# One weight transfer, a bias spread by a product, a reordered start and a last product in four parts

## The edit

The three transfers of weights, projection and broadcast biases become one transfer of all weights (197 KB) ahead of everything on ScalarE's queue and one of a single row of biases, which a product with a column of ones spreads over the partitions. On VectorE the statistics of batch 1 go between the two sets of dots of batch 0, those of batch 3 behind the g parts of batch 2, and `column_exponents(1)` ahead of the first attention. On ScalarE `relu_centred(1)` goes ahead of `column_exponentials(0)`, and in turn 3 `keep_turned` ahead of `relu_centred`. GpSimd adds the biases of batches 0 and 1 earlier. Four warming products are dropped. x of batch 3 is loaded behind adjacency 2. The last batch's second half is multiplied, projected and finished in three parts of 2, 1 and 1 blocks of 128 nodes, instead of one product and two projections, each part in a bank of its own. In what the diff leaves out, the waits follow the new names.

```diff
@@ -36,7 +36,7 @@
     x_d = x.rearrange("b (p t) f -> b p (t f)", t=T)
     out_d = out.rearrange("b (p t) f -> b p (t f)", t=T)
-    last_parts = (slice(0, HT), slice(HT, HT + HT // 2), slice(HT + HT // 2, T))
+    last_parts = (slice(0, HT), slice(HT, T - 2), slice(T - 2, T - 1), slice(T - 1, T))
     def at(op, b, *args):
         if 0 <= b < B:
@@ -112,12 +112,13 @@
         hr_sb = sb("hr_sb", [P, F])
         hs_sb = sb("hs_sb", [P, 1])
-        proj_sb = sb("proj_sb", [P, F + 2 + T])
-        w0t_sb, a_sb, ba_sb = proj_sb[:, 0:F], proj_sb[:, F:F + 2], proj_sb[:, F + 2:F + 2 + T]
+        weights_sb = sb("weights_sb", [P, 3 * F + 2 + T])
+        w0t_sb, w0_sb, w1t_sb = (weights_sb[:, F * i:F * (i + 1)] for i in range(3))
+        a_sb, ba_sb = weights_sb[:, 3 * F:3 * F + 2], weights_sb[:, 3 * F + 2:3 * F + 2 + T]
+        row_sb = sb("row_sb", [1, 2 * F + 1])
+        one_sb = sb("one_sb", [1, P])
         rows_sb = sb("rows_sb", [P, 2 * F + 1])
         bw_sb, b1_sb, al_sb = rows_sb[:, 0:F], rows_sb[:, F:2 * F], rows_sb[:, 2 * F:2 * F + 1]
-        weights_sb = sb("weights_sb", [P, 2 * F])
-        w0_sb, w1t_sb = weights_sb[:, 0:F], weights_sb[:, F:2 * F]
         b1r_sb = sb("b1r_sb", [P, 2, F])
         b1h_sb = sb("b1h_sb", [P, 2, F], BF16)
         b1p_sb = sb("b1p_sb", [P, HT, F], BF16)
...
@@ -167,6 +168,14 @@
         r_done, hs_done, turned, s_done = sem("r_done"), sem("hs_done"), sem("turned"), sem("s_done")
         q_done, gt_done, y_done = sem("q_done"), sem("gt_done"), sem("y_done")
+
+        gt_last = (GT[:, 0, :], GT[:, 1, :], Q, S)
+        y_last = (Y[:, 0, :], Y[:, 1, :], R, WA[:].rearrange("p i f -> p (i f)"))
+
+        def of_last(banks, i):
+
+            t = last_parts[i]
+            return banks[i][:, 0:F * (t.stop - t.start)]
         block = ctx.enter_context(nc.Block())
@@ -194,14 +203,12 @@
             load_x(1)
             for c in range(1, CHUNKS):
                 load_chunk(0, c)
-            sp.dma_start(rows_sb[:], rows.broadcast_to((P, 2 * F + 1))).then_inc(rows_in, 16)
-            sp.dma_start(weights_sb[:], weights).then_inc(weights_in, 16)
             for c in range(CHUNKS - 1):
                 load_chunk(1, c)
             load_x(2)
-            load_x(3)
             load_chunk(1, CHUNKS - 1)
             load_adj(2)
+            load_x(3)
             for b in range(3, B):
                 at(load_x, b + 1)
                 load_adj(b)
...
@@ -296,19 +303,19 @@
             pool.wait_ge(root_ready, 1)
             variance1(0)
             e_parts(0)
+            pool.wait_ge(rows_ready, 1)
+            add_bias(0, 0)
             variance1(1)
+            add_bias(0, 1)
             e_parts(1)
-            pool.wait_ge(rows_in, 16)
             pool.wait_ge(g_ready, 1)
-            add_bias(0, 0)
-            add_bias(0, 1)
+            add_bias(1, 0)
+            add_bias(1, 1)
             set_up_bias()
             root2(0, 0)
-            add_bias(1, 0)
             root2(0, 1)
             lower_part(0, 0)
             variance1(2)
-            add_bias(1, 1)
             lower_part(0, 1)
             e_parts(2)
             add_bias(2, 0)
...
@@ -476,24 +483,23 @@
             dve.wait_ge(wa_done, 1)
             dots(0, 0)
             row_exponents(0)
+            stats1(1)
             dots(0, 1)
             column_exponents(0)
             column_weights(0)
-            stats1(1)
             dots(1, 0)
             row_exponents(1)
             g_parts(0)
             dots(1, 1)
+            column_exponents(1)
             add_attention(0, 0)
             stats2(0, 0)
             moments2(0, 0)
-            column_exponents(1)
             column_weights(1)
             add_attention(0, 1)
             stats2(0, 1)
             moments2(0, 1)
             stats1(2)
-            stats1(3)
             g_parts(1)
             dots(2, 0)
@@ -503,16 +509,17 @@
             column_exponents(2)
             column_weights(2)
             g_parts(2)
+            stats1(3)
+            scale_negative(0, 0, half(0))
+            attend(2)
             dots(3, 0)
-            attend(2)
             row_exponents(3)
             dots(3, 1)
             column_exponents(3)
-            scale_negative(0, 0, half(0))
+            add_positive(0, 0, half(0), y[:, half(0), :])
             column_weights(3)
-            add_positive(0, 0, half(0), y[:, half(0), :])
+            stats1(4)
             finish(0, 1)
-            stats1(4)
             for t in range(3, B - 1):
                 g_parts(t)
...
@@ -595,6 +600,12 @@
                 since(act, y_done, 2 * (b - 1) + h + 1)
                 run(gt_sb[:, 512 * h:512 * (h + 1)], GT[:, h, :], ACT.Copy, scale=ROOT / H_SCALE).then_inc(gt_ready, 1)
+            def copy_last(i):
+                b, t = B - 1, last_parts[i]
+                act.wait_ge(gt_done, 2 * b + i + 1)
+                act.wait_ge(y_done, 2 * b)
+                run(gt_sb[:, P * t.start:P * t.stop], of_last(gt_last, i), ACT.Copy, scale=ROOT / H_SCALE).then_inc(gt_ready, 1)
+
             def negative(b, h):
                 act.wait_ge(y_done, 2 * b + h + 1)
                 since(act, px_ready, 2 * (b - 1) + h + 1)
...
@@ -620,15 +631,18 @@
                 act.wait_ge(out_ready, 2 * b + 2)
                 act.dma_start(out_d[b], out_sb[b % RING][:].rearrange("p t f -> p (t f)")).then_inc(out_stored[b % RING], 16)
-            act.dma_start(proj_sb[:], proj).then_inc(proj_in, 16)
+            act.dma_start(weights_sb[:], weights).then_inc(weights_in, 16)
+            act.dma_start(row_sb[:], rows).then_inc(row_in, 16)
             act.wait_ge(zero_ready, 1)
             run(warm_sb[:], zero_sb[:], ACT.Exp).then_inc(warmed, 1)
             relu_centred(0)
+            act.wait_ge(rows_done, 1)
+            run(rows_sb[:], GT[:, 0, 0:2 * F + 1], ACT.Copy).then_inc(rows_ready, 1)
             row_exponentials(0)
+            relu_centred(1)
             column_exponentials(0)
             copy_sum(0)
             keep_turned(0)
-            relu_centred(1)
             row_exponentials(1)
             column_exponentials(1)
             normalise(0, 0)
@@ -640,13 +654,13 @@
             relu_centred(2)
             set_up_bias()
             row_exponentials(2)
-            relu_centred(3)
             copy_product(0, 0)
             copy_product(0, 1)
             column_exponentials(2)
+            negative(0, 0)
             copy_sum(2)
-            negative(0, 0)
             keep_turned(2)
+            relu_centred(3)
             normalise(1, 0)
             upper_part(1, 0)
             normalise(1, 1)
@@ -658,8 +672,11 @@
             copy_product(1, 1)
             copy_sum(3)
             for t in range(3, B):
+                if t == 3:
+                    keep_turned(t)
                 at(relu_centred, t + 1)
-                keep_turned(t)
+                if t > 3:
+                    keep_turned(t)
                 normalise(t - 1, 0)
                 upper_part(t - 1, 0)
                 normalise(t - 1, 1)
@@ -683,23 +700,30 @@
             upper_part(b, 1)
             negative(b - 1, 0)
             negative(b - 1, 1)
-            copy_product(b, 0)
-            copy_product(b, 1)
-            for i, part in enumerate(last_parts):
-                negative_last(i, part)
+            copy_last(0)
+            negative_last(0, last_parts[0])
+            copy_last(1)
+            copy_last(2)
+            negative_last(1, last_parts[1])
+            copy_last(3)
+            negative_last(2, last_parts[2])
+            negative_last(3, last_parts[3])
             for s in range(RING):
-                act.wait_ge(out_stored[s], 16 * (len(range(s, B, RING)) + (2 if s == (B - 1) % RING else 0)))
+                act.wait_ge(out_stored[s], 16 * (len(range(s, B, RING)) + (len(last_parts) - 1 if s == (B - 1) % RING else 0)))
         @block.tensor
         def _(pe):
             mm = nc.tensor.matmul
             def set_up():
-                pe.wait_ge(proj_in, 16)
+                pe.wait_ge(weights_in, 16)
                 for i in range(2):
                     ins = mm(WA[:, i, :], a_sb[:, 1 - i:2 - i].broadcast_to((P, P)), w0t_sb,
                              start=True, stop=True)
                 ins.then_inc(wa_done, 1)
+                pe.wait_ge(one_ready, 1)
+                pe.wait_ge(row_in, 16)
+                mm(GT[:, 0, 0:2 * F + 1], one_sb[:], row_sb[:], start=True, stop=True).then_inc(rows_done, 1)
             def keep_warm(n):
                 for i in range(n):
@@ -767,10 +791,20 @@
                         for h in range(2):
                             product(b, h, range(first, first + HT), (part,))
-            def project_last(i, bank):
+            def product_last(i, blocks):
                 b, t = B - 1, last_parts[i]
-                w = F * (t.stop - t.start)
-                mm(bank[:, 0:w], ones_sb[:], b1p_sb[:, 0:t.stop - t.start, :].rearrange("p u f -> p (u f)"), start=True, stop=False)
```

(55 more changed lines are left out.)

## What the kernel has to compute

```python
h = jnp.maximum(_layernorm(x, axis=-1), 0.0)
XW = jnp.einsum('bnf,fo->bno', h, W0)
s_j = jnp.einsum('bnf,f->bn', XW, a[0, :f]); s_i = jnp.einsum('bnf,f->bn', XW, a[0, f:])
den = jnp.exp(s_i[:, :, None] + s_j[:, None, :] + bias_a[None, None, :])
num = jnp.einsum('bik,bkj->bij', A, den)
att = jnp.where(num != 0, den / jnp.where(num != 0, num, 1.0), 0.0)
x = x + jnp.einsum('bij,bjf->bif', A, jnp.einsum('bij,bjf->bif', att, XW)) + bias_W
h = jnp.maximum(_layernorm(x, axis=-1), 0.0)
g = jnp.einsum('bnm,bmo->bno', A, jnp.einsum('bnf,of->bno', h, W1)) + bias
x = x + jnp.where(g >= 0, g, prelu_a[0] * g)
```

## The kernel as it stood

| | |
|---|---|
| median of 3 runs (lowest, highest) | 150.33 us (149.06, 153.1) |
| profiled execution: time, span | 149.02 us, 146.9 us |
| TensorE busy | 122.7 us (84%) |
| VectorE busy | 116.9 us (80%) |
| ScalarE, GpSimd busy | 80.8 us, 87.7 us |
| chain that ended last, by engine | PE 63%, DVE 17%, DMA 10% |
| mean granted clock of TensorE | 0.96 |

### Profiler output for the unedited kernel

One profiled execution on the slowest core, in us unless ns is written; L12 is line 12 of the kernel. 1 busy time (PEld: TensorE's weight loads), 2 busy tenths in 40 slices (PEclk: granted clock), 3 DMA queues, 4 the chain that ended last, 5 costly groups with the idle time before them and its releaser, 6 DMA issues.

```text
span 146.9 us, 4452 instructions
## 1 busy us (share of the span) xinstructions
PE 122.7 (84%) x1592; PEld 79.8 (54%) x1605; DVE 116.9 (80%) x620; ACT 80.8 (55%) x215; POOL 87.7 (60%) x165
## 2 busy tenths in 40 slices
PE   0307289996998999499999999999999999999960
PEld 0205273555387547394488448844974596437450
DVE  2478588999986999869968999899989738982643
ACT  4241600698637814892189529934992467493350
POOL 0251577796787579977766978787878506440000
PEclk9999999999699999659999999999999999999997
DMA  3999999999979957995089989995999133003024
GB/s 136 420 434 426 272 426 409 427 417 428 402 261 422 419 243 252 417 424 203 0 297 365 429 349 351 370 424 178 366 400 423 74 143 145 2 0 143 32 110 143
DMA packets 7652, 42.54 MB, mean 290 GB/s; under 512 B 848, under 2 KB 1488, under 8 KB 3536
## 3 DMA queue, kind: packets, MB, share of 16 engines
q1 hardware_dynamic: 6768, 39.59, 68.3%
q10 hardware_dynamic: 864, 2.69, 4.6%
HBM read 38.08 MB, written 4.19 MB: 288 GB/s over the span
## 4 chain that ended last, share of the span: by engine, by line
PE 63%; DVE 17%; DMA 10%; issue 3%; ACT 2%; SPq 2%; DVEq 0%; ACTq 0%
PE GT L759 33%; DMA weights_sb<-weights 10%; PE Y L784 10%; PE Q L727 9%; PE R L716 6%; DVE st_sb L360 3%; DVE x_sb L418 3%; PE S L746 2%; DVE st_sb L425 2%; DVE px_sb L454 2%; PE S L736 2%; DVE out_sb L462 2%; ACT r_sb L559 1%; SPq L184 1%; DVE prod_sb L369 1%
## 5 line engine op out<-in xcount | busy, mean ns | idle before, releaser
L759 PE MATMUL GT<-adj_sb,hi_sb 128*128 128x512 bf16 x128 | 35.5, 403 | 0.0
L759 PE MATMUL GT<-adj_sb,lo_sb 128*128 128x512 bf16 x128 | 33.9, 387 | 0.0
L369 DVE SCALAR_TENSOR_TENSOR prod_sb<-r_sb,WA 128x128 f32<-128x128 f32 x128 | 28.0, 281 | 3.9 <-ACT r_sb L559 3.8
L584 ACT ACTIVATE h_sb<-x_sb,nb_sb,rs_sb 128x128 f32<-128x128 f32 x64 | 26.2, 481 | 4.5 <-POOL nb_sb L264 4.5
L282 POOL TENSOR_TENSOR lo_sb<-h_sb,hi_sb 128x512 f16<-128x512 f32 x14 | 16.2, 1159 | 12.6 <-ACT hi_sb L591 12.1
L559 ACT ACTIVATE r_sb<-x_sb,nm_sb 128x128 f32<-128x128 f32 x64 | 19.5, 388 | 6.6 <-DVE nm_sb L363 6.1
L276 POOL TENSOR_TENSOR xb_sb<-x_sb,rows_sb 128x512 f32<-128x512 f32 x16 | 20.4, 1280 | 2.3 <-DVE g_sb L407 1.8
L759 PEld LDWEIGHTS GT<-adj_sb,hi_sb 128*128 128x128 f16 x128 | 12.7, 100 | 16.0 <-issue 2.1
L759 PEld LDWEIGHTS GT<-adj_sb,lo_sb 128*128 128x128 f16 x128 | 12.2, 97 | 16.5 <-issue 0.5
L716 PE MATMUL R<-e_sb,adj_sb 128*128 128x3 bf16 x512 | 15.2, 165 | 5.7 <-POOL e_sb L271 5.0
L716 PEld LDWEIGHTS R<-e_sb,adj_sb 128*128 128x128 bf16 x512 | 14.5, 98 | 8.7 <-issue 7.6
(11 more groups left out here) (87 smaller groups left out, 154.5 us busy)
## 6 DMA issues: line engine op xcount, KB each, us to landing
adj_sb<-adj SPq DMA_DIRECT2D x32, 1024.0 KB, 10.4
x_sb<-x SPq DMA_DIRECT2D x8, 512.0 KB, 10.0
out<-out_sb ACTq DMA_DIRECT2D x5, 512.0 KB, 9.0
out<-out_sb SPq DMA_DIRECT2D x2, 512.0 KB, 2.6
out<-out_sb SPq DMA_DIRECT2D x1, 256.0 KB, 2.0
out<-out_sb SPq DMA_DIRECT2D x2, 128.0 KB, 1.9
rows_sb<-rows SPq DMA_DIRECT2D x1, 128.5 KB, 13.9
weights_sb<-weights SPq DMA_DIRECT2D x1, 128.0 KB, 14.7
```

What stands on the lines that cost most here:

```text
L369: ins = stt(prod_sb[:, u, :], r1_sb[b % X_RING][:, u, :], ROOT / 2.0, WA[:, i, :], ALU.mult, ALU.mult, accum_out=dots_sb[:, i, u:u + 1])
L584: ins = run(h2_sb[:, u, :], x1_sb[b % X1_RING][:, u, :], ACT.Relu, scale=rs2_sb[s][:, u:u + 1], bias=nb2_sb[s][:, u:u + 1])
L759: ins = mm(GT[:, h, :], (hi_sb, lo_sb)[part][b % RING][:, c, :], adj_hi[b % ADJ_RING][:, HT * h:HT * (h + 1), c, :], start=(c == 0 and par ...
```

## Measured

Slower: a run takes 0.83% more time than it did.

The changed kernel took 151.7 us (median of 20 runs, 149.46 to 154.8) against 150.06 us of the kernel before beside it: a ratio of 1.0083, 95% interval 1.0048 to 1.0117. The ratio is taken from the faster executions of both kernels, those within 1.5% of the fastest, so it is not the quotient of the two medians. The changed kernel is a little slower, where 145.6 us and a clear gain were forecast. Its profiled execution took 149.88 us with a span of 147.6 us, near the low end of its runs; the traces therefore show less of a difference than the medians.

A forecast was written before the change was run, and what follows sets the result against it. VectorE and TensorE were taken to bound the kernel in turn. Gains of 4.0 us in batches 1 to 3 and 0.8 at the end, less 0.3, gave about 4.5 us from 150.33; predicted 145.6 us, range 143.3 to 148.6.

The forecast's parts named there:

- every gap in the first 62 us pushes all later batches back by its length: From batch 2 on, VectorE and TensorE work nearly without a gap, so gains carry to the end; no size of its own.
- The weights and the start of batch 0: First batch: early statistics and dots bring g forward perhaps 0.3 us, a larger first transfer may cancel it; later x costs 0.3.
- 1.1 us from a VectorE operation in the g parts of batch 1 that GpSimd had stretched: At 33.26 us: a small VectorE operation takes 1.26 us instead of 0.17; GpSimd's earlier bias addition saves 1.1 us.
- 0.8 us at the g parts of batch 3 from fewer warming products and statistics moved away: Batch 3: fewer warming products and its statistics behind g of batch 2 bring its g parts forward another 0.8 us.
- The copy of the turned sum first, 2.1 us: At 61.75 us: TensorE idled 2.13 us for ScalarE's copy behind batch 4's eight activations; copying first saves 2.1 us.
- The last product in parts, 0.8 us: At the end: last products, projections and pointwise work overlap in parts, with 32 more products; 0.8 us net gain.
- Fewer warming products and stalls of VectorE: Slower end: two more low-clock stretches, 1.5 us each, VectorE stalls 1.3 us, split products 0.8 us; 153.5 us, chance 0.04.

## Looking back

### Why the prediction was wrong

The prediction was a gain of about 4.5 us, summed from single waits; measured was a loss of 0.8% (interval 0.5 to 1.2%), about 1.2 us.

**The main cause** of the measured outcome is a line of the diff that neither the description of the change nor the prediction takes up, so that its cost stood at nothing: ScalarE's eight centred values of batch 3 (2.45 us) were moved from 36.60 us, where ScalarE waited 1.61 us right behind them, to 46.51 us, right ahead of the normalising of batch 1. TensorE's product of batch 1 then waited 2.36 us for its operand and started at 51.30 us instead of 48.59. With these eight activations alone put behind the upper parts of batch 1, the ratio to the kernel before went from 1.0083 to 0.992, 2.4 us. The forecast took one ScalarE wait of 2.13 us off TensorE, and the diff put another of 2.36 us there; by the durations the two cancel.

These 2.4 us turn a gain of about 1.2 us into the loss. The other 3.3 us of the 5.7 us between forecast and result are terms that did not reach the end. The premise behind them, that every gap in the first 62 us pushes all later batches back by its length, failed, as the steps below show.

**The weights and the start of batch 0**: forecast as 0.3 us won and 0.3 us lost, of which the sum took only the loss. This held within 0.1 us. x came 0.32 us later (first statistics at 4.87 instead of 4.55 us) and g of batch 0 0.11 us earlier, at 19.53.

**1.1 us from a VectorE operation in the g parts of batch 1 that GpSimd had stretched, and 0.8 us at the g parts of batch 3 from fewer warming products and statistics moved away**: this step failed. The g parts of batch 1 ended at 34.91 us instead of 34.52, and those of batch 3 at 62.92 instead of 60.43. At batch 1 the time that VectorE saved became a wait of 2.42 us for the row sums, which TensorE finishes behind its warming products and the first products of batch 0. At batch 3 two chains were late. TensorE's row sums ended at 60.98 us behind the late product of batch 1. VectorE, which now had the statistics of batch 3 behind g of batch 2 and a stretched operation of 1.83 us at 59.07, was busy until 61.55. Nor did the collisions with GpSimd go: operations that GpSimd's large ones stretched cost VectorE 6.4 us in the first 90 us, 2.95 before (each over 0.25 us above the median of its own kind, added up). The place that the moved addition cleared at 33 us was filled by the next GpSimd operation, and new collisions stood at 21, 54, 59, 65 and 80 us. The moved additions did not cause them: with GpSimd's old order in the changed kernel such operations cost about 7 us, g of batch 1 came 1.35 us later, and the ratio was 1.0158 (1.0091 to 1.0225).

**The copy of the turned sum first, 2.1 us**: the wait went as forecast, but its length was not its worth. As the only change to the kernel before, it gave 0.9972 (0.9927 to 1.0016), about 0.4 us, not to be told from nothing. The prediction carried the gain through to the end in the steady batches, and that is what failed. Another lead went the same way. With the loading, the statistics and the centred values of batch 3 put back where the kernel before has them, g of batch 3 came at 62.44 us and the ratio was 0.9939. With VectorE's order around the second attention put back as well, g of batch 3 came at 60.49 us, 1.95 us ahead, and the ratio stayed (0.9935). In the traces, 1.33 us of the lead went between the g parts of batches 5 and 6, where the granted clock was 0.50 to 0.82 in 12 us and eight products took 3.21 us instead of 1.97. Part of the lead reached the end where the clock was higher: the four executions at a mean clock of 0.971 to 0.977 had spans of 145.3 to 145.9 us, against 146.0 to 147.4 us without that order at 0.971 to 0.973. But the other eight of its twelve were longer.

The two levels of the granted clock are those that the Trainium skill states on its page "TensorE: Matmul & The Clock Gate" (Part 1: The HAM clock gate): 2.4 GHz with the gate open, 1.2 GHz throttled. The trace agrees: the granted clock reads 1.00, and 0.50 in the middle of a low stretch, as from 60 to 64 us in the kernel before.

**The last product in parts, 0.8 us**: right. From the start of the product of batch 6 to the end of the span the changed kernel takes 23.23 us, the kernel before 24.34 us; 1.1 us were won, with 32 more products in it. No run tried it by itself.

**Fewer warming products and stalls of VectorE**, named as the way to a slower end: neither is shown as the cause. The two more stretches of low clock are not to be seen: both kernels have two in their traces, and the changed kernel's executions had a median clock of 0.96, as those of the kernel before. TensorE did run slower where the warming products were dropped: putting them back sped up the column sums (1.08 to 0.64 us) and the warming products behind them (2.15 to 1.30 us). The time stayed at 1.0054 (1.0004 to 1.0103), while TensorE's wait for the upper parts of batch 1 grew to 3.23 us. Nor do the terms of that slower end give its 153.5 us: 3.0, 1.3 and 0.8 us on 150.33 are 155.4 us. The forecast of 145.6 us also lies 0.2 us under its own sum of 145.8.

What is left open is the way from the 2.36 us wait to the end. In the profiled execution with the eight activations moved back, g of batch 3 ends at 62.81 us, hardly earlier than 62.92, though the ratio fell by 1.6%. That execution was longer than most of its kind and had a stretch of low clock at 48 to 52 us. That the earlier start of the product gives TensorE slack to take such a stretch without pushing g back fits its rows, but it was not tried by itself.

### What to carry to other kernels

A wait removed is worth what the next wait leaves of it. When a diff reorders an engine, go down that engine's list and ask of each thing moved what stands right behind its new place and who waits for that: here 2.45 us of ScalarE work for batch 3, moved later, cost 2.4 us, while the removed wait of 2.13 us was worth some 0.4 us by itself. Where two engines are both nearly full, a gain found in a gap of one should be counted in full only after it has been followed through the other for a batch or two.

### What the runs showed of the hardware

Small VectorE operations with both inputs in SBUF (the tiles named _sb) waited for large GpSimd ones to end. In the changed kernel the operation at 21.22 us, usually 0.17 us, ended at 22.16, and GpSimd's additions at 22.14. A larger one at 59.07 us took 1.83 us, where 0.74 us is usual, while two GpSimd additions, 2.5 us elsewhere, took 2.96. Dots that read one input from PSUM (where TensorE's products stand) were not stretched: they took 0.28 us beside the same additions, as elsewhere. The Trainium skill says so on its page "SBUF — State Buffer" (Who interferes with whom): a VectorE instruction with two SBUF inputs contends with a GpSimd instruction that reads SBUF. The trace agrees.

TensorE's clock also cost time. Each trace had one to four stretches of some 4 us or more in which the granted clock fell to about half (1.2 GHz), at different places for different orders of work, and the mean clock of one and the same program varied from execution to execution (0.950 to 0.988 in the changed kernel). A low stretch can come without a long wait: the one near 81 us in the changed kernel came while TensorE was busy 21.00 of the 22 us from 60 to 82 us.
